# Four GNN layers on one core: layer 1's score terms between VectorE's two message sums, and ScalarE's copy ahead of the tanh

## The diff under test

On ScalarE the copy of the selector products of the lot three ahead is issued before the tanh of the next pair. On VectorE the first of a pair's two message sums is issued before the score terms and the score sum of the next pair, so that these stand between the two message sums.

```diff
                     if ahead[4]:
                         selectors(*ahead[4])
+                    if ahead[3]:
+                        copy_yc(*ahead[3])
                     if k % 2 == 1 and ahead[1]:
                         attention(ahead[1][0], ahead[1][1] // 2)
-                    if ahead[3]:
-                        copy_yc(*ahead[3])
                     act.wait_ge(onehot_ready[k], i + 1)
...
                     products(i, k)
                     products(i, k + 1)
+                    messages(i, k)
                     if ahead:
                         score_terms(*ahead)
                         score_sum(*ahead)
-                    messages(i, k)
                     messages(i, k + 1)
```

## What the kernel has to compute

```python
x = h[src]; y = h[dst]; c = w_comp[etype]                  # per edge
xb = jnp.einsum('ei,bio->ebo', x, weight)                  # 16 bases
msg = jnp.einsum('eb,ebo->eo', c, xb)
x_hat = x @ A1_w.T + A1_b
y_hat = y @ A2_w.T + A2_b + rel_emb[etype]
a = jnp.tanh(jax.nn.relu(jnp.sum(x_hat * y_hat, axis=-1) / scale))
nei = jax.ops.segment_sum(a[:, None] * msg, dst, num_segments=N)
```

## Baseline

| | |
|---|---|
| median of 3 runs | 10233.57 us (10232.6 to 10235.44) |
| the profiled execution: its time, its span | 10233.23 us, 10231.4 us |
| busy: GpSimd, VectorE, ScalarE, TensorE | 6687.8, 4919.9, 2396.1, 2109.0 us |
| layer 1's score terms, first to last start | 2682.3 to 5557.2 us |

### Its profile

One profiled execution on the slowest core, in us unless ns is written; L12 is line 12 of the kernel. 1 busy time (PEld: TensorE's weight loads), 2 busy tenths in 40 slices (PEclk: granted clock), 3 DMA queues, 4 the chain that ended last, 5 costly groups with the idle time before them and its releaser, 6 DMA issues.

```text
span 10231.4 us, 67231 instructions
## 1 busy us (share of the span) xinstructions
PE 2109.0 (21%) x13526; PEld 1929.1 (19%) x13527; DVE 4919.9 (48%) x6705; ACT 2396.1 (23%) x6476; POOL 6687.8 (65%) x6608
## 2 busy tenths in 40 slices
PE   0000000004656556555554000000003000000003
PEld 0000000002555555555554000000002000000002
DVE  5443433343577777777676333333335333333334
ACT  1000000000666666666664000000000000000000
POOL 6777777764355555555554777777774777777774
PEclk6555555556655555555555555555556555555556
DMA  4222222221666666666664222122221222212121
GB/s 118 70 69 79 76 71 75 72 72 30 214 197 201 198 196 199 196 197 201 195 199 148 62 57 61 57 58 60 57 61 41 62 57 61 57 57 61 57 59 44
DMA packets 598262, 1048.72 MB, mean 102 GB/s; under 512 B 139039, under 2 KB 281260, under 8 KB 595021
## 3 DMA queue, kind: packets, MB, share of 16 engines
q0 software_dynamic: 291296, 549.59, 20.6%
q1 hardware_dynamic: 306923, 498.63, 14.2%
HBM read 694.25 MB, written 356.69 MB: 103 GB/s over the span
## 4 chain that ended last, share of the span: by engine, by line
POOL 51%; issue 26%; DVE 10%; another core or an unknown queue 6%; PE 3%; DMA 3%; ACT 1%; POOLq 0%; DVEq 0%; ACTq 0%; SPq 0%
POOL lanes L693 47%; POOL arena L693 4%; DVE lanes L1436 4%; DMA arena<-table,idx 2%; DVE tT L1430 2%; DVE arena L1430 1%; PE ps L1531 1%; PE ps L1572 0%; DVE arena L1408 0%; PE ps L1671 0%; PE ps L1549 0%; DVE arena L1320 0%; PE ps L1625 0%; DVE arena L1316 0%
## 5 line engine op out<-in xcount | busy, mean ns | idle before, releaser
L693 POOL DMA_INDIRECT lanes<-table,idx x4692 | 4884.8, 1041 | 1771.0 <-issue 1621.4
L693 POOL DMA_INDIRECT arena<-table,idx x1664 | 1573.5, 946 | 1424.7 <-DVE arena L1430 792.3
L1200 DVE TENSOR_TENSOR ps<-arena,ps 128x384 f32<-128x384 f32 (+1 forms) x1176 | 663.3, 564 | 1408.6 <-issue 975.3
L1205 DVE TENSOR_TENSOR arena<-arena,ps 128x512 f32<-128x512 f32 (+1 forms) x1176 | 821.7, 699 | 388.5 <-remote 265.6
L1549 PE MATMUL ps<-arena,next_onehot 128*128 128x512 f32 (+1 forms) x168 | 82.7, 657 | 4473.9 <-DVE arena L1303 4463.5
L1671 PE MATMUL ps<-t,arena 128*128 x3328 | 955.4, 400 | 27.8 <-issue 27.8
L770 ACT COPY idx<-src_rows 128x16 int32 (+1 forms) x294 | 58.6, 202 | 3790.2 <-DMA lanes<-table,idx 3768.3
L1549 PEld LDWEIGHTS ps<-arena,next_onehot 128*128 128x128 f32 x168 | 36.2, 230 | 4520.4 <-DVE arena L1303 4467.4
L1671 PEld LDWEIGHTS ps<-t,arena 128*128 128x128 f32 x3328 | 862.5, 319 | 22.1 <-issue 22.0
L1198 DVE TENSOR_TENSOR arena<-arena,ps 128x512 f32<-128x512 f32 (+1 forms) x1176 | 817.7, 695 | 85.7 <-DVE arena L1205 33.5
L1531 PE MATMUL ps<-lanes 128*128 128x32 f32 x3328 | 752.0, 402 | 302.9 <-issue 244.2
(11 more groups left out here) (227 smaller groups left out, 3485.8 us busy)
## 6 DMA issues: line engine op xcount, KB each, us to landing
running_sums<-arena SPq DMA_DIRECT2D x194, 1024.0 KB
arena<-step_rows SPq DMA_DIRECT2D x416, 256.0 KB
running_sums<-arena SPq DMA_DIRECT2D x97, 1088.0 KB
lanes<-table,idx POOLq DMA_INDIRECT x4692
arena<-table,idx POOLq DMA_INDIRECT x1664
table<-arena SPq DMA_DIRECT2D x24, 1088.0 KB, 5.2
lanes<-in_edge_attr SPq DMA_DIRECT2D x49, 256.0 KB
lanes<-in_edge_attr SPq DMA_DIRECT2D x48, 192.0 KB
```

The lines of the kernel that those rows point to most:

```text
L693: pool.indirect_dma_start(out=into, out_offset=None, in_=tableD[l], in_offset=bass.IndirectOffsetOnAxis(ap=index, axis=0)).then_inc(there, 16)
L1200: tt(new_[:, :, :, w:KEEP * w], by_pairs(prev[:, :, 0:(KEEP - 1) * w]), per_run(l, k, 1, u, KEEP - 1), ALU.mult).then_inc(link[u], 1)
L1205: tt(by_pairs(now[:, :, u]), hold, new_, ALU.add).then_inc(link[u], 1)
```

## Timing with the edit

Slower: a run takes 0.69% more time than it did.

| | before | after |
|---|---|---|
| median | 10228.97 us (10 runs) | 10300.99 us (9 runs, 10272.08 to 10343.27) |
| profiled execution: span | 10231.4 us | 10313.4 us |
| starts of the coefficients in layer 1, first to last | 2686.6 to 5562.4 us | 2681.8 to 5646.8 us |
| busy: VectorE, ScalarE, GpSimd | 4919.9, 2396.1, 6687.8 us | 4918.6, 2419.8, 6699.6 us |

The changed kernel takes 1.0069 times as long (95% interval 1.0052 to 1.0086), 72 us more by the medians. In the profiled executions layer 1 is 89 us longer (2965.0 for 2875.8 us, from the first to the last start of the coefficients), about what the span gained (82 us). The engines' work is nearly the same. The traces and all counts in them are of one execution of each kernel, while the executions of the changed kernel spread over 71 us.

A forecast was written before the change was run, and what follows sets the result against it. Layer 1 was taken as bound by a loop of VectorE's products, TensorE's scatter and the next coefficients, about 13.8 us a pair. The change added 0 to it, with a few us allowed: 10232 us, range 10212 to 10250.

The forecast's parts named there:

- The loop through TensorE: In layer 1, products, TensorE's scatter and the next coefficients were said to set a pair's time, about 13.8 us.
- the sum on the loop is 0: Layer 1: moving a message sum (2.27 us) and the copy was said to add nothing to products, scatter and coefficients.
- The long wait before the score terms: VectorE's 11.53 us idle, longest of 149.9 us such waits; message sums could fill 54 us at most over 24 waits.
- The argument that TensorE's wait would take back what is filled: On VectorE: coefficients still wait 0.73 us for the scatter after the longest wait, so only a few us are gained.
- ScalarE's slack: ScalarE, held 2.3 us longer by the tanh, has 4.65 us idle before its next selector copy; some 2.3 us remain.
- The slower side: ScalarE's copies about 0.3 us late in 104 pairs: 31 us, 10265 us; chance 0.19 of over 0.2% slower.
- The copy ahead of the tanh: ScalarE's earlier selector copy was said to bring nothing, as its reader stands behind TensorE's scatter.

## Looking back

### Why the prediction was wrong

Forecast was 10232 us, no change, with a range of 10212 to 10250 us; the kernel took 10300.99 us against 10228.97 us.

**The main cause.** Layer 1 goes over pairs of lots, and for each pair GpSimd issues eight gathers. VectorE's new order makes GpSimd's gathers run on without a break, 15 or 16 of them, twice as often, and TensorE's completion signals come late in such a run. With a pair's time taken from one start of the coefficients to the next, the profiled layer 1 had 16 pairs of over 17 us before and 31 after, one for each unbroken run (16 and 31), and the pairs that were neither long nor ahead of a long one kept their mean (13.74 and 13.75 us). With VectorE's half of the change alone the ratio to the kernel before was 1.0125 and there were 34 such runs; with ScalarE's half alone it was 1.0018 and 16. A wait was then put on GpSimd that starts a pair's eight gathers only when TensorE's signal for the edge terms of an earlier lot has come. With it the changed kernel had no unbroken run left and took 10169.13 us; the kernel before, with 4 such runs left and its long pairs at most 19.1 instead of 22.6 us, took 10203.36 us on the same chip. So where the runs are cut short the change is a gain of 34 us.

**The loop through TensorE.** The prediction has the pair's time set by a loop: VectorE's products, TensorE's scatter, then VectorE's next coefficients. That fits the rows: the coefficients wait only for the tanh and for the scatter, and the tanh is long done in the pair that was read. The step that failed is "the sum on the loop is 0". It took TensorE's scatter and edge terms to signal a fixed time after their inputs, whatever the other engines do, and GpSimd's gathers are in no term of it. In the changed kernel's long pair the edge terms stand in the trace up to 3517.8 us and their signal is acted on at 3532.04. The Trainium skill, "Perfetto Trace Analysis", section "Tensor Engine Instruction (MATMUL, LD_WEIGHTS)", states that the profiler works out a matmul's end from its size and does not observe it; the trace is in keeping with that, as the shown end and the released copy stand 14.2 us apart, but whether the matmul itself or only its signal is late it does not tell. So the start of the operation that waits is the end to go by.

**The long wait before the score terms** (11.53 us in the stretch that was read) was taken as a thing that is there anyway, in which a message sum could hide. It was the sign of the loss: it stands in one of the pairs of over 17 us, of which the kernel had 16 before and 31 after. Waits before the score terms grew from 149.9 to 279.4 us where they were to shrink by up to 54. Why TensorE was late in that pair, and how often that would come, was not asked. The argument that TensorE's wait would take back what is filled does not hold where it could be tested: with the wait on GpSimd in both kernels, the change takes 38 us off the waits before the score terms, and only 6 us come back before the coefficients.

**ScalarE's slack** was read from one pair: 4.65 us idle before the next copy, 2.3 us left. In a pair of the changed kernel 2.32 us are left, as forecast. The tanh is indeed later: ScalarE's idle time before it rose from 51.3 to 270.6 us. With VectorE's order as before, the copy ahead of the tanh and one more operation of 1.90 us behind each tanh, the kernel took 1.0221 times as long as before, with 41 unbroken runs, so that lateness alone can upset the rhythm. That it is how VectorE's half does it here is likely but not shown: with the tanh put some 2.4 us later in ScalarE's stream, behind the distances of the next lot, the unbroken runs went back to 16, but the coefficients then waited 282.0 us for the tanh and the ratio was 1.0108.

**The slower side** was named (ScalarE's slack used up, 31 us, 10265 us), as a small delay of the copies in many pairs. The loss is of another form: 15 more long pairs, while the usual ones did not change. Both kernels have 15 long pairs that begin with a stop of 2.05 us of GpSimd; the new ones begin without such a stop.

**The copy ahead of the tanh** was put at nothing. With VectorE's old order it costs 0.18% (0.08 to 0.28%). With the new one it seems to help: without it the ratio was 1.0125 (1.0098 to 1.0152, four runs), with it 1.0069 (1.0052 to 1.0086). How it would help is not shown.

What stays open: by what path a run of gathers holds back TensorE's signal, and what in VectorE's new order turns a usual pair into one of 9.9 to 10.6 us, behind which each unbroken run's long pair stands.

### What to carry to other kernels

Where most turns of a loop take about the same time and now and then one is far longer, count the long ones and find what precedes them before costing a reordering: the mean wait hides a rhythm that a shift of 2 us can break. When GpSimd's gathers and TensorE's completion signals are in one loop, look at how many gathers are issued in a row, and try a wait that keeps them in short runs. Here it brought 0.2% to the kernel before and 1.2% to the changed one, though GpSimd then waited at it 84 times for up to 2.6 us in the changed kernel. Take the end of a matmul from the operation that waits for it, not from its row.

### What the runs showed of the hardware that was not expected

- The time from TensorE's last recorded matmul to the release of what waits for it is not fixed. In the changed kernel a copy started at 3511.31 without any idle time, 1.6 us behind the end that the trace gives for its edge terms; the next one started 14.2 us behind, in a run of 16 gathers. In a usual pair of the kernel before it was 3.1 us (4009.0 and 4012.18). With runs of at most 8 gathers the longest idle time of the copy was 4.9 us, and 8.7 us where four runs of 15 were left. VectorE's signal came at once in the same stretch: the tanh at 3513.93 started 0.03 us after the score sum.
- GpSimd, issuing a gather every 1.25 us, stopped for about 2.05 us 15 times in layer 1, in the kernel before and in the changed one. The stops go by the count of gathers and not by time: in both traces 104 gathers lie between one and the next, while the time between them was 179 to 185 us before and 179 to 196 us after. What makes them is open.
- The same kernel before took 10219.88 us on one chip and 10294.71 us on another, 0.7% apart, as much as the effect that was to be measured.
